# A four-layer graph network: tails handled bank by bank, and new shares of the edge scatter

**Profile.** How to read it: one execution, slowest core, us unless ns; L and a number is a source line. 1 busy time by engine, 2 the same in 40 slices (tenths; PEclk the granted TensorE clock), 3 DMA queues, 4 the chain that set the end, 5 groups by cost and what they waited for, 6 DMA issues and landing times. The chain is left out here.

```text
span 2088.7 us, 50937 instructions
## 1 busy us (share of the span) xinstructions
PE 1719.2 (82%) x18502; PEld 1559.8 (75%) x18502; DVE 1531.2 (73%) x3762; ACT 807.5 (39%) x1694; POOL 1054.9 (51%) x997
## 2 busy tenths in 40 slices
PE   0699999999619638823699999999999739999996
PEld 0488888888519538823588888888888539999995
DVE  7978889797443352352588888888888459999992
ACT  1477777777120020003466656566565220000001
POOL 2218888888577486656777777777400200000000
PEclk9999999999759858956799999999999759999996
DMA  2657787877429457712899999999864009999980
GB/s 68 254 225 262 291 294 279 307 274 281 196 62 377 160 204 281 267 38 89 283 288 280 290 297 277 292 280 289 242 195 146 0 19 377 393 375 386 383 319 26
DMA packets 154635, 503.72 MB, mean 241 GB/s; under 512 B 32531, under 2 KB 32531, under 8 KB 142986
## 3 DMA queue, kind: packets, MB, share of 16 engines
q1 hardware_dynamic: 114084, 329.77, 46.3%
q0 software_dynamic: 32368, 106.55, 14.6%
q10 hardware_dynamic: 7920, 64.00, 7.8%
HBM read 341.59 MB, written 158.62 MB: 239 GB/s over the span
## 5 line engine op out<-in xcount | busy, mean ns | idle before, releaser
L1035 POOL DMA_INDIRECT slots<-row_stage,rows_i x800 | 944.0, 1180 | 274.0 <-issue 226.2
L1989 ACT ACTIVATE m_both<-ps,unpower 128x1536 f32<-128x1536 f32 x147 | 226.6, 1542 | 52.8 <-PE ps L1920 52.7
L1933 PE MATMUL ps<-t,m_both 128*97 128x80 f32 x2350 | 235.3, 253 | 2.3 <-DVE t L2044 2.3
L1266 PE MATMUL ps<-hot_cd,hot_src 125*128 125x300 f16 (+2 forms) x800 | 221.9, 277 | 13.3 <-DVE hot_low L1133 12.6
L2135 PE MATMUL ps<-p_hot,p_msg 128*96 128x80 f32 x2350 | 228.7, 250 | 3.1 <-DVE p_msg L2172 2.9
L1933 PEld LDWEIGHTS ps<-t,m_both 128*97 128x97 f32 x2350 | 213.8, 166 | 11.8 <-DVE t L2044 2.4
L1270 PE MATMUL ps<-hot_cd,hot_low 125*128 125x300 f16 (+2 forms) x800 | 221.2, 277 | 0.0
L1268 PE MATMUL ps<-hot_cd,hot_high 125*128 125x300 f16 (+2 forms) x800 | 221.2, 277 | 0.0
L1920 PE MATMUL ps<-store,m_sel 125*128 125x192 f16 x2350 | 220.7, 247 | 0.0
L1395 PE MATMUL ps<-step_blocks,store 125*96 125x200 f16 x2000 | 178.6, 250 | 47.7 <-PEq L314 41.5
L2135 PEld LDWEIGHTS ps<-p_hot,p_msg 128*96 128x96 f32 x2350 | 212.1, 165 | 4.5 <-issue 3.4
(11 more groups left out here) (272 smaller groups left out, 2740.6 us busy)
## 6 DMA issues: line engine op xcount, KB each, us to landing
slots<-clear SPq DMA_DIRECT2D x147, 520.0 KB, 5.1
pairs<-slots SPq DMA_DIRECT2D x108, 520.0 KB, 6.5
row_stage<-in_edge_rows POOLq DMA_DIRECT2D x46, 1105.0 KB
m_rows<-slots SPq DMA_DIRECT2D x93, 520.0 KB
p_rows<-slots SPq DMA_DIRECT2D x93, 520.0 KB, 6.3
m_src<-src_rows SPq DMA_DIRECT2D x147, 256.0 KB
p_src<-src_rows SPq DMA_DIRECT2D x147, 256.0 KB
step_blocks<-blocks ACTq DMA_DIRECT2D x30, 1250.0 KB, 9.1
```

The source lines that it names most:

```text
L1035: pool.indirect_dma_start(slots, bass.IndirectOffsetOnAxis(ap=rows_i[:, j:j + 1], axis=0), row_stage[s % 2][:, k, :], None).then_inc(scatt ...
L1266: pe.matmul(window(bank), hot_src[r][:, k, :], cells, start=(k == COVER[0]), stop=(k == COVER[-1]))
L1933: mm = pe.matmul(ps[0:F1, SCATTER_BANK + s % 2, 0:WIN_PART], both[i % 3][:, k, 0, :], hot[i % 3][:, k, :], start=(c == 0), stop=(c == C - 1))
L1989: nc.scalar.activation(both[i % 3][:].rearrange("p (q g) b f -> p q (g b) f", g=2)[:, :, :, 0:F], ps[:, 0:Q, 0:4 * F].rearrange("p q (g f) ...
```

**Starting point.**

| what | us |
|---|---|
| median of 3 runs (lowest, highest) | 2090.72 (2090.67, 2092.80) |
| the profiled execution's own time, its span | 2090.39, 2088.7 |
| TensorE busy | 1719.2 (82%) |
| VectorE busy | 1531.2 (73%) |
| GpSimd busy | 1054.9 (51%) |
| indirect DMA issues on GpSimd (L1035), 800 | 944.0 busy, 1.180 mean |

**Reference program.**

```python
def layernorm(x): return (x - mean(x)) / sqrt(var(x) + eps)
h = relu(layernorm(x))
x = x + L0(h)       # h @ W, gathered by src, times edge_weight, summed by dst; + bias; layernorm * gamma + beta
h = relu(layernorm(x))
x = x + L1(h)       # twice: layernorm(tanh(segment_sum((h @ W)[src] * norm, dst) + b)) * g + be
h = relu(layernorm(x))
x = x + L2(h)       # gated edge MLP on [h[src], edge_attr_32], summed by dst, update MLP, layernorm(h + update)
h = relu(layernorm(x))
x = x + L3(h)       # gelu(h @ W_pre + b_pre)[src] * edge_attr_96, summed by dst, two-layer MLP
```

**Modification.** Layers' tails add each bank's bias, take its tangent and gather its statistics as soon as the bank is projected, where before all five banks were added first; the square root of the degree goes to a tile of its own and comes behind the first layer norm's root; the statistics of `l2_tail` are interleaved in the same way. The scatter shares become 186, 29, 58, 30, 58, 37 and 402.

```diff
-        def statistics(dve, link, src, var_ready, std_ready, k):
+        def statistics(dve, link, src, var_ready, std_ready, k, bank_ready=None):
             for c in range(C):
+                if bank_ready is not None and c % PER_BANK == 0:
+                    bank_ready(c // PER_BANK)
                 last = nc.vector.bn_stats(halves[:, c, :], src(c))
...
# l0_tail, ScalarE
-                        act.wait_ge(deg_ready, 1)
-                        nc.scalar.activation(std[:], deg[:], ACT.Sqrt).then_inc(sdeg, 1)
...
                         root(act, var_ready, std_ready, 0)
+                        act.wait_ge(deg_ready, 1)
+                        nc.scalar.activation(std_deg[:], deg[:], ACT.Sqrt).then_inc(sdeg, 1)
...
# l0_tail, VectorE
-                        for b in range(BANKS):
+                        def biased(b):
                             dve.wait_ge(projected, b + 1)
-                            last = nc.vector.tensor_tensor(in_banks(t[:])[:, b], banks(F1)[:, b, :, 0:F],
-                                                           bank_rows(L0_bias), ALU.add)
-                        link(last)
+                            link(nc.vector.tensor_tensor(in_banks(t[:])[:, b], banks(F1)[:, b, :, 0:F],
+                                                         bank_rows(L0_bias), ALU.add))
+                        statistics(dve, link, lambda c: t[:, c, :], var_ready, std_ready, 0, biased)
                         nc.vector.tensor_scalar(deg[:]...).then_inc(deg_ready, 1)
                         dve.wait_ge(sdeg, 1)
-                        link(nc.vector.reciprocal(dis[:], std[:]))
-                        statistics(dve, link, lambda c: t[:, c, :], var_ready, std_ready, 0)
+                        link(nc.vector.reciprocal(dis[:], std_deg[:]))
...
# l1_middle and l1_tail_all, ScalarE
+        def tanh_banks(act, z_ready, tanh_done):
+            for b in range(BANKS):
+                act.wait_ge(z_ready, b + 1)
+                nc.scalar.activation(in_banks(h[:])[:, b], in_banks(t[:])[:, b], ACT.Tanh).then_inc(tanh_done, 1)
...
# l1_tail, VectorE
             for b in range(BANKS):
                 dve.wait_ge(projected, b + 1)
-                last = nc.vector.tensor_tensor(
+                link(nc.vector.tensor_tensor(
                     in_banks(t[:])[:, b], banks(F)[:, b],
-                    dis[:, b * PER_BANK:(b + 1) * PER_BANK].unsqueeze(2).to_broadcast([PN, PER_BANK, F]), ALU.mult)
-            link(last)
-            nc.vector.tensor_tensor(t[:], t[:], node_rows(L1_b[k]), ALU.add).then_inc(z_ready, 1)
-            dve.wait_ge(tanh_done, 1)
-            statistics(dve, link, lambda c: h[:, c, :], var_ready, std_ready, 0)
+                    dis[:, b * PER_BANK:(b + 1) * PER_BANK].unsqueeze(2).to_broadcast([PN, PER_BANK, F]), ALU.mult))
+                nc.vector.tensor_tensor(in_banks(t[:])[:, b], in_banks(t[:])[:, b], bank_rows(L1_b[k]),
+                                        ALU.add).then_inc(z_ready, 1)
+            statistics(dve, link, lambda c: h[:, c, :], var_ready, std_ready, 0,
+                       lambda b: dve.wait_ge(tanh_done, b + 1))
...
# l2_tail, VectorE: the addition as summed_bank(b), called from statistics as biased is
...
-        UNTIL = (188, 228, 293, 328, 393, 441)
+        UNTIL = (186, 215, 273, 303, 361, 398)
```

More of the change, by code:

```diff
@@ L144, in program @@
         rstd = sb("rstd", [PN, C])
+        std_deg = sb("std_deg", [PN, C])
         deg = sb("deg", [PN, C])
@@ L1530, in _ @@
                     def _(act):
-                        act.wait_ge(z_ready, 1)
-                        nc.scalar.activation(h[:], t[:], ACT.Tanh).then_inc(tanh_done, 1)
+                        tanh_banks(act, z_ready, tanh_done)
                         root(act, var_ready, std_ready, 0)
@@ L1708, in _, with summed_bank @@
                         link = linker(dve, steps)
-                        for b in range(BANKS):
+                        def summed_bank(b):
                             dve.wait_ge(projected, b + 1)
[L1711 to L1714, removed]
+                            link(nc.vector.tensor_tensor(in_banks(t[:])[:, b], banks(F)[:, b], in_banks(h[:])[:, b],
+                                                         ALU.add))
+                        statistics(dve, link, lambda c: t[:, c, :], var_ready, std_ready, 0, summed_bank)
                         normalize(dve, link, t, L2_g, lambda c: x_beta[:, c, :], x, beta_ready)
```

**After the run.** Run time went down by 1.6%.

| | us |
|---|---|
| before, median of 4 runs (lowest, highest) | 2091.40 (2090.67, 2092.80) |
| after, median of 4 runs (lowest, highest) | 2056.69 (2054.20, 2061.24) |
| ratio after to before, 95% interval | 0.9836, 0.9817 to 0.9854 |
| the profiled execution after: its own time, its span | 2055.79, 2054.2 |
| forecast | 2053, range 2045 to 2061 |

What follows compares the result with a forecast made beforehand. The prediction took GpSimd's scatter to bound the first three tails and TensorE the MLP pass. From 2090.7 us it took 35 for those tails and 3 for the fourth, giving 2052.7; it predicted 2053 us, range 2045 to 2061.

Steps and rivals of the forecast that it cites:

- GpSimd sets the end of the first three tails: First three tails: GpSimd's scatter, not VectorE, ends them, before and after the change, then last by some 5 to 10 us.
- The tiles taken out are worth 14 + 7 + 14 us: First three tails: removing 11, 5 and 11 scatter tiles at 1.27 to 1.35 us each saves about 35 us.
- Seven tiles less in each block pass bring nothing: Two block passes: losing 7 tiles each is free, as GpSimd was done about 20 us before them.
- 43 more tiles in the MLP pass cost tenths of a us: MLP pass: 60 us more scatter beside a TensorE 99.75% busy costs some tenths of a us, ending about 1517.
- The rival: MLP pass: 402 tiles at 1.61 us run out of scattered rows, 42 us waiting, 2095 us; slower by over 0.2%: chance 0.03.
- the fourth tail gains 3 us: Fourth tail, no scatter: statistics overlap with the projections all but the last bank's, saving 3.3 us less semaphores, so 3 us.
- the parts forecast as free: Two block passes, 7 tiles fewer each, claimed free; MLP pass, 43 tiles more, claimed to cost some tenths of a us.

**Why the prediction was right.**

The main cause of the measured 34.7 us is the new split of the scatter tiles. Before, GpSimd was still issuing scatter tiles 12 to 18 us after every other engine had finished each of the first three tails (`l0_tail`, `l1_middle`, `l1_tail_all`), and the whole core waited for it. Taking 11, 5 and 11 tiles away shortened those tails by 13.8, 5.6 and 15.8 us, 35.2 together. With the new shares alone, and the old tails, the kernel took 0.9865 of the time before (0.9826 to 0.9903), with both parts 0.9836 (0.9817 to 0.9854), and with the new tails alone 0.9988 (0.9968 to 1.0008).

Point by point:

- *GpSimd sets the end of the first three tails, and the reordered work of VectorE and ScalarE is hidden there.* Held. After the change ScalarE ends the first tail's work at 596.1, 3.3 us sooner after the start of the stage, and the stage still lasts until GpSimd's tile at 602.2. It was to end last by 5 to 10 us; it did by 6.1, 11.2 and 4.6. The hiding was not complete: the new order made GpSimd's own tiles a little shorter, which is 1.6 us in the three tails. When ten more tiles were taken out of each tail, GpSimd ended first, and then the order counted: 2025.85 us with the new tails, 2041.39 with the old.
- *The tiles taken out are worth 14 + 7 + 14 us, at 1.27 to 1.35 us each with the restaging between them.* Held within 2 us each: 13.8, 5.6, 15.8. From the start of a stage to its last tile GpSimd took 15.0, 5.3 and 14.8 us less. The rest is the border behind that tile, from its end to the first work of the next stage, on which the forecast had no term: it took 1.2 us more at the first (5.3 instead of 4.1) and 0.3 and 1.0 less at the second and third. That these cancel is luck.
- *Seven tiles less in each block pass bring nothing.* Held as to scatter: GpSimd idles 33.9 and 31.5 us at their ends instead of 22.8 and 20.1. The first pass nevertheless became 1.8 us longer, about 1.5 of it by TensorE's clock (below).
- *43 more tiles in the MLP pass cost tenths of a us.* This is the term that was off, and not through scatter: the pass took 646.6 us instead of 644.8. The profiles of all six kernels give no order by its tiles: 644.8 and 646.1 us with 359, 646.6 and 646.4 with 402, 648.9 and 642.5 with 412. With one profile of each, what makes most of the difference stays open. In the longest of them one piece can be read: TensorE waited 2.20 us for a read of scattered rows, and its granted clock was at 0.50, the lower level, right behind that. The timeline of TensorE, and a window:

```profile
1048.89 0.23 PE L1902 MATMUL ps<-ident,pairs 128*8 128x128 f16 x1 [2.20 <-DMA pairs<-slots]
```

```profile
1050.20:1053.50 3.30, 3.30 (x29) 2.66 (x28) 1.76 (x5) 0.17 (x1) 2.39 (x4) 0.50 0.87 247
```

  Scatter in the pass ended at 1520.2 where 1517 was forecast, and the last read of scattered rows was issued at 1564.5 where 1561 was.
- *The rival, that the MLP pass runs out of scattered rows and the time is 2095 us,* did not occur, not even with 412 tiles, where the last tile was issued 32 and 28 us before the last read of scattered rows, with the new and with the old tails. A tile cost 1.40 us in the pass with 359, 402 and 412 tiles alike. But the margin has shrunk from 103 us before the change to 44 after it, and to these.
- *Without scatter beside it the fourth tail gains 3 us.* Held: 3.2 us in the trace. The time of the kernel with the new tails alone is too spread to show it (0.9988, with 1 inside the interval).

The forecast was a gain of 38 us to 2052.7, and the medians differ by 34.7, at 2056.7. In the profiled execution the parts forecast as free came out 1.8 + 0.2 + 1.8 = 3.8 us longer, about the size of what is missing. Runs of the changed kernel spread over 7 us, and the rows of one trace could not show that.

For the first of these, the first block pass, the rows name the clock. Windows of its start, before and after the change (stretch, its length, TensorE busy with its matmuls in brackets, then the other engines; the granted clock is third from the end):

```profile
621.80:624.00 2.20, 2.15 (x13) 2.19 (x14) 0.00 (x0) 0.00 (x0) 1.23 (x2) 0.50 0.00 0
624.00:626.00 2.00, 2.00 (x22) 2.00 (x21) 0.00 (x0) 0.00 (x0) 1.69 (x3) 0.84 0.20 67
626.00:628.00 2.00, 2.00 (x26) 2.00 (x25) 0.11 (x1) 0.00 (x0) 1.54 (x2) 1.00 0.91 212
628.00:632.00 4.00, 4.00 (x49) 4.00 (x48) 1.56 (x10) 0.00 (x0) 2.94 (x4) 1.00 1.01 402
```

```profile
607.50:609.70 2.20, 2.13 (x13) 2.16 (x14) 0.00 (x0) 0.00 (x0) 1.21 (x2) 0.50 0.00 0
609.70:611.70 2.00, 2.00 (x14) 2.00 (x13) 0.00 (x0) 0.00 (x0) 1.70 (x2) 0.50 0.20 67
611.70:613.70 2.00, 2.00 (x16) 2.00 (x15) 0.00 (x0) 0.00 (x0) 1.39 (x3) 0.60 0.19 65
```

TensorE had been idle for 24.0 us ahead of the first and for 13.9 us ahead of the second. Before the change it got its full clock, 2.4 GHz, within the second window; after it, it stayed at 0.50, or 1.2 GHz, through the second and most of the third. 14 matmuls instead of 22 in the second window and 16 instead of 26 in the third are 18 matmuls late, at 49 in 4 us about 1.5 of the 1.8 us. The other kernels go the same way. The clock rose in the third window with the new tails alone (110.0 us for the pass) and with the new shares alone (110.3 us), and in the second with ten more tiles out of each tail (108.7 us with the new tails, 109.2 with the old). So it came late with either part alone and with both, and early with neither and with the further shares; one profile of each kernel does not tell what decides it. The Trainium skill, "TensorE: Matmul & The Clock Gate", "Part 1: The HAM clock gate", says that an engine which has idled starts at the lower clock and that the moment at which it is raised differs from run to run. The rows agree: 0.50 in the first window of both, and a rise in the second window in one and in the third in the other.

**What to carry to other kernels.**

Where stages end together, write down for each stage when each engine finished; the shares of busy time over the span said nothing of this (GpSimd 51%, TensorE 82%), while GpSimd's idle time at each border, 4 to 5 us where it ended last and 20 to 23 us where it did not, named it at once. Background work that can run beside any stage belongs where another engine is the limit: here 27 tiles left the three tails that waited for them, with 16 more from other stages, for one where TensorE was full, and they cost nothing that could be measured. Rebalance before, or together with, making the other engines' work shorter: the same reordering was worth 1.9 us with the old split, which is not clear of nothing, and 15.5 us once GpSimd was out of the way. The split of this change stopped short: with ten more tiles out of each tail the kernel took 0.9672 of the time before, against 0.9836. How far that can go was not tried; one bound is the margin by which the tiles still come before the reads of them, 28 to 32 us in those kernels.

**What the runs showed that was not expected.**

The border between two stages is dearer when GpSimd's scatter ends last: 3.4 to 5.4 us from its last tile to the next stage's first work (607.57 - 602.20 = 5.4 in the first border after the change), against 0.7 us from ScalarE's last copy in the kernel with ten more tiles out of each tail, where GpSimd had finished 9.7 us before. The last tile's rows landed 1.4 us after the issue had ended at the second and third border after the change, so a wait for them could fill that part and would leave about 2.0 and 2.5 us. What fills the border was not tried. It means that a stage balanced to the us still loses several us when the scatter tile is the last to end.

The new order also made one VectorE addition nearly eight times longer. In the third tail GpSimd adds `x_beta` at the start, and VectorE's bias addition, which now comes inside that time, has to sit it out. Timelines of the changed kernel, GpSimd and then VectorE:

```profile
886.56 5.34 POOL L1426 TENSOR_TENSOR x_beta<-x,L_gnn_be 125x2400 f32<-125x2400 f32 x1
```

```profile
886.63 0.66 DVE L1519 TENSOR_TENSOR t<-ps,dis 125x480 f32<-125x480 f32 x1 [3.94 <-PE ps L405]
887.32 5.09 DVE L1522 TENSOR_TENSOR t<-t,L_gnn_b 125x480 f32<-125x480 f32 x1
892.34 0.64 DVE L1519 TENSOR_TENSOR t<-ps,dis 125x480 f32<-125x480 f32 x1
893.02 0.66 DVE L1522 TENSOR_TENSOR t<-t,L_gnn_b 125x480 f32<-125x480 f32 x1
```

The addition with both inputs in SBUF (the on-chip memory beside PSUM) took 5.09 us instead of 0.66 and ended at 892.4, half a us after GpSimd's at 891.9; the multiplication that reads PSUM ran beside the same GpSimd operation in 0.66 us. The Trainium skill, "SBUF — State Buffer", "Who interferes with whom", says that a VectorE instruction with two SBUF inputs contends with a GpSimd instruction that reads SBUF, and one with a single SBUF input outside the two-port modes does not; both rows agree. It cost little, since the banks behind it were projected meanwhile: from the start of the stage to the end of the statistics it took 17.7 us, against 17.4 in the second tail, where GpSimd adds nothing.
